# State-space mixer: x transpositions and next decay products issued before the diagonal block in TensorE's first unit of each chunk

## What was changed

In the first unit of each chunk (s = 0), the four x transpositions of the next chunk and the two decay products go from behind the diagonal block to ahead of it, with their waits. The chunk sums (L336) stay behind it. In the units s = 1 to 3 the decay products stay where they were, and no other engine's stream is edited.

```diff
--- before.py
+++ after.py
@@ -293,6 +293,18 @@
                 q, s = m // 4, m % 4
                 n = 16 * i + m
                 c = 4 * i + q
+                if inside(i, 4, q + 1, CHUNKS) and s == 0:
+                    t0 = in_ring(c + 1)
+                    pe.wait_ge(final, 16 * ((c + 1) // 4) + 4)
+                    if c < 0:
+                        pe.wait_ge(rest_ready, TILES)
+                        pe.wait_ge(rows_in, 32)
+                    wait(pe, state_ready, 8 * (c + 1))
+                    for k in range(4):
+                        mm = nc.tensor.transpose(ps_turn[:, k * P:(k + 1) * P], xbc[:, k, t0:t0 + P], ident[:])
+                    mm.then_inc(xt_done, 1)
+                if s == 0:
+                    next_decay(i, m)
                 if inside(i, 4, q, CHUNKS):
 
                     pe.wait_ge(g_ready, n + 1)
@@ -320,15 +332,6 @@
                     grp = (c + 1) // 4
                     sl = (q + 1) % 2
                     if s == 0:
-                        pe.wait_ge(final, 16 * grp + 4)
-                        if c < 0:
-                            pe.wait_ge(rest_ready, TILES)
-                            pe.wait_ge(rows_in, 32)
-                        wait(pe, state_ready, 8 * (c + 1))
-                        for k in range(4):
-                            mm = nc.tensor.transpose(ps_turn[:, k * P:(k + 1) * P], xbc[:, k, tok], ident[:])
-                        mm.then_inc(xt_done, 1)
-
                         if inside(i, 4, q, CHUNKS):
                             pe.wait_ge(stage_read, n + 1)
                         wait(pe, cb_ready, 2 * (c + 1))
@@ -348,17 +351,8 @@
                         pe.wait_ge(state_ready, 8 * (c + 1) + 4)
                         from_state(t0, 1)
                         to_state(1)
-                if inside(i, 16, m + 2, UNITS):
-                    k = ((m + 2) // 2) % 2
-                    if s % 2 == 0:
-                        pe.wait_ge(parts_in[k], 144 * ((n + 2) // 4 + 1))
-
-                    wait(pe, exp_done, n + 2)
-                    for t in range(2):
-                        g = 2 * (s % 2) + t
-                        mm = nc.tensor.matmul(ps_decay[:, t, :], stat[:, k, g, :], mov[:, k, g * 512:(g + 1) * 512],
-                                              start=True, stop=True)
-                    mm.then_inc(decay_done, 1)
+                if s > 0:
+                    next_decay(i, m)
                 if inside(i, 4, q + 1, CHUNKS) and s in (1, 2):
 
                     t0 = in_ring(c + 1)
@@ -435,6 +429,21 @@
                         col = (2 * (s % 2) + t) * P
                         mm = nc.tensor.transpose(ps_diag[:, col:col + P], turned_y[:, m % 2, t], ident[:])
                     mm.then_inc(diag_done, 1)
+
+            def next_decay(i, m):
+
+                n, s = 16 * i + m, m % 4
+                if inside(i, 16, m + 2, UNITS):
+                    k = ((m + 2) // 2) % 2
+                    if s % 2 == 0:
+                        pe.wait_ge(parts_in[k], 144 * ((n + 2) // 4 + 1))
+
+                    wait(pe, exp_done, n + 2)
+                    for t in range(2):
+                        g = 2 * (s % 2) + t
+                        mm = nc.tensor.matmul(ps_decay[:, t, :], stat[:, k, g, :], mov[:, k, g * 512:(g + 1) * 512],
+                                              start=True, stop=True)
+                    mm.then_inc(decay_done, 1)
 
             def scores(t0, odd):
 
```

## The program it belongs to

```python
D_MODEL = 256; D_INNER = 512; D_STATE = 64
N_QK_HEADS = 8; N_V_HEADS = 64; CHUNK = 128; KSIZE = 4
...
xBCzA = jnp.einsum('bld,ed->ble', input_, in_proj_w)
...
y = jax.lax.conv_general_dilated(xt, conv1d_weight, (1,), [(KSIZE - 1, 0)], ...)
xBC = jax.nn.silu(jnp.transpose(y + conv1d_bias[None, :, None], (0, 2, 1)))
...
A_cum = jnp.cumsum(A, axis=-1)
Lm = jnp.exp(segsum(A))
Y_diag = jnp.einsum('bcshn,bczhn,bhcsz,bczhp->bcshp', Cm, Bm, Lm, X)
decay_states = jnp.exp(A_cum[..., -1:] - A_cum)
states = jnp.einsum('bcshn,bhcs,bcshp->bchpn', Bm, decay_states, X)
...
Y_off = jnp.einsum('bcshn,bchpn,bhcs->bcshp', Cm, states, state_decay_out)
...
out = jnp.einsum('bld,ed->ble', yf * jax.nn.silu(z + z_bias), out_proj_w)
```

## The kernel as it stood

| | value |
|---|---|
| median of 3 runs | 792.79 us (790.04 to 795.07) |
| the profiled execution's own time | 794.08 us |
| its span, slowest core | 792.3 us |
| busy over the span | PE 640.5, DVE 575.4, ACT 364.4, POOL 344.7 us |
| busy in the stretch 200 to 250 us | PE 41.99, DVE 47.01, ACT 27.46, POOL 31.83 us |
| granted TensorE clock in that stretch | 0.90 |
| x transpositions (L329), first and last start | 68.9 and 406.1 us |

### Profiler output for the unedited kernel

One profiled execution on the slowest core, in us unless ns is written; L12 is line 12 of the kernel. 1 busy time (PEld: TensorE's weight loads), 2 busy tenths in 40 slices (PEclk: granted clock), 3 DMA queues, 4 the chain that ended last, 5 costly groups with the idle time before them and its releaser, 6 DMA issues. The chain is left out here.

```text
span 792.3 us, 14350 instructions; the slowest of 8 cores (779.0 to 792.3 us)
## 1 busy us (share of the span) xinstructions
PE 640.5 (81%) x5258; PEld 506.0 (64%) x5258; DVE 575.4 (73%) x1165; ACT 364.4 (46%) x649; POOL 344.7 (44%) x303
## 2 busy tenths in 40 slices
PE   5657988999698998988887279987996867498992
PEld 5545766667566776766654258876896744367882
DVE  3974899958999699987685397765986567545555
ACT  4744665556466665556542044432774401241220
POOL 4842655465655665556876040000543315212231
PEclk9975988989799998899998579997997878588998
DMA  8101000000000000003000410004231000000000
GB/s 257 63 7 31 6 10 13 13 11 12 4 14 12 12 14 6 11 13 133 15 14 16 128 48 1 1 1 139 93 120 30 2 1 1 5 1 0 1 1 27
DMA packets 32325, 25.48 MB, mean 32 GB/s; under 512 B 16264, under 2 KB 27972, under 8 KB 32256
## 3 DMA queue, kind: packets, MB, share of 16 engines
q1 hardware_dynamic: 30640, 22.97, 10.0%
q10 hardware_dynamic: 1616, 1.61, 0.6%
HBM read 23.24 MB, written 1.31 MB: 31 GB/s over the span
## 5 line engine op out<-in xcount | busy, mean ns | idle before, releaser
L711 POOL TENSOR_TENSOR mix_decay<-mix_decay,mix_cb 128x512 f32<-128x512 f32 x128 | 170.9, 1358 | 44.9 <-ACT mix_cb L574 25.9
L788 DVE SCALAR_TENSOR_TENSOR mix_xbc<-mix_ps_proj,keep_small,mix_xbc 128x512 f32<-128x512 f32 x144 | 108.0, 750 | 12.3 <-ACT mix_xbc L601 8.1
L567 ACT ACTIVATE mix_decay<-mix_ps_decay 128x1024 f32<-128x1024 f32 x64 | 65.7, 1026 | 46.5 <-PE mix_ps_decay L359 44.7
L74 PE MATMUL mix_ps_proj<-keep_x_hi,keep_w_hi 128*128 128x512 f32 x128 | 66.0, 516 | 11.2 <-DVE mix_xbc L788 8.5
L312 PE MATMUL mix_ps_misc<-mix_decay,mix_x_blocks 128*32 128x128 f32 x1024 | 43.7, 291 | 33.3 <-DVE all_u L844 25.2
L867 DVE TENSOR_TENSOR mix_state<-mix_state,mix_sums 64x256 f32<-64x256 f32 x64 | 45.6, 712 | 17.7 <-PE mix_ps_off L454 16.3
L808 DVE SCALAR_TENSOR_TENSOR mix_xbc<-mix_th,mix_xbc 128x512 f32<-128x512 f32 x48 | 51.0, 1062 | 8.7 <-ACT mix_th L583 8.7
L76 PE MATMUL mix_ps_proj<-keep_x_hi,keep_w_lo 128*128 128x512 f32 x128 | 56.2, 439 | 0.0
L75 PE MATMUL mix_ps_proj<-keep_x_lo,keep_w_hi 128*128 128x512 f32 x128 | 55.9, 437 | 0.0
L312 PEld LDWEIGHTS mix_ps_misc<-mix_decay,mix_x_blocks 128*32 128x32 f32 x1024 | 25.8, 113 | 46.1 <-issue 36.9
L601 ACT ACTIVATE mix_xbc<-mix_ps_proj,keep_small 128x512 f32<-128x512 f32 x48 | 37.3, 777 | 31.1 <-PE mix_ps_proj L76 31.1
(11 more groups left out here) (403 smaller groups left out, 1900.5 us busy)
## 6 DMA issues: line engine op xcount, KB each, us to landing
sum_gu_raw<-w_gate_up SPq DMA_DIRECT2D x8, 512.0 KB, 4.4
keep_mov<-parts_scratch SPq DMA_DIRECT2D x192, 4.0 KB
all_u<-x_groups SPq DMA_DIRECT2D x4, 512.0 KB, 9.4
mix_xbc<-w_proj SPq DMA_DIRECT2D x4, 512.0 KB, 10.2
mix_x_res<-x SPq DMA_DIRECT2D x16, 128.0 KB, 2.0
sum_d_raw<-w_down SPq DMA_DIRECT2D x8, 256.0 KB, 4.9
keep_stat<-parts_scratch SPq DMA_DIRECT2D x96, 8.0 KB
mix_xbc<-w1T SPq DMA_DIRECT2D x1, 768.0 KB, 5.9
```

What stands on the lines that cost most here:

```text
L74: nc.tensor.matmul(out, l_hi, r_hi, start=first, stop=False)
L567: nc.scalar.activation(decay[:, m % 2], ps_decay[:], ACT.Exp).then_inc(exp_done, 1)
L711: mm = nc.gpsimd.tensor_tensor(d4[:, t], d4[:, t], cb[:, sc % 2, g:g + 1, :].broadcast_to([P, 8, Q]), ALU.mult)
L788: mm = nc.vector.scalar_tensor_tensor(to, ps_proj[:, tile % 2], conv_w[:, j, 3 - d:4 - d], to, ALU.mult, ALU.add)
```

## On the chip

Run time went down by 1.6%.

The changed kernel takes 782.84 us, median of 4 runs (779.42 to 783.9), against 793.26 us (790.04 to 795.07) for the kernel before on the same chip: ratio 0.984, 95% interval 0.9805 to 0.9875. The change makes it 1.6% faster.

A forecast was written before the change was run, and what follows sets the result against it. The prediction took VectorE as the tightest engine of the mixer's chunk loop, busy 47.01 of 50 us. It summed 792.8 - 12 (waits) + 2 (eviction) - 3 (clock) to about 780 us, 769 to 791 in 8 of 10 cases.

The forecast's parts named there:

- The place: Mixer's chunk loop, where TensorE stands still ahead of the diagonal block until VectorE's residual addition, 13 times, 24.7 us in all.
- The step that failed: Behind the residual addition: some 1.7 us less TensorE work brings sums, exponentials and tanh 1 to 1.8 us earlier.
- 14.9 us of waits: VectorE's waits over the mixer's loop: 8.0 us for the sums and 6.9 us for the tanh; four fifths counted as gain.
- The unit picked to price the gain: Traced unit at low clock: transpositions 1.12 us, decay products 1.06; ScalarE's exponential waited 0.47 us, VectorE 1.11 until the tanh.
- The term that was mis-sized: TensorE resting less ahead of the unit may see the low clock for less time, worth perhaps 3 us.
- 12 us for the order: Mixer's loop: gain from VectorE no longer waiting for sums and tanh, four fifths of 14.9 us.
- The cost: Diagonal block's eviction exposed ahead of the sums: about 0.3 us in 15 chunks, mostly within slack, 2 us.
- The way to a slower kernel: Chunks with TensorE's gap under 1.3 us: later diagonal block, 0.8 us lost in 16 chunks, 805 us; over 1% slower: 0.07.

## Review

### Why the prediction came true in its time and not in its reasons

The forecast was 780 us (769 to 791) and faster; measured were 782.84 us. A chunk below is the loop from one of VectorE's residual additions to the next; in convolution chunks VectorE is busy 21 us and more, in the three gate chunks, whose projected tiles need no convolution taps, about 15 us. The place was right, and so was the base of it: TensorE stood idle for VectorE ahead of each chunk's first diagonal block, 24.7 us in all, and the transpositions and decay products can run in that gap.

**The main cause, as the runs show it.** It is TensorE's granted clock, and only in second place the work taken out of TensorE's queue behind the residual addition; what the runs pin down of that is a race between VectorE and GpSimd. First, a filled gap keeps the clock up in the convolution chunks: with unused copies of the transpositions and decay products in the gap, and all of the real work still behind it, the kernel took 787.2 us against 794.05 us (ratio 0.9917), and convolution chunks that took 24.6 us at a granted clock of 0.86 took 21.9 us at 1.00. Second, the moved work brings a tanh 0.2 us earlier, and in a gate chunk at full clock VectorE's gating product then starts just ahead of a GpSimd product instead of 0.09 us behind it, takes 0.73 instead of 1.74 us, and the chunk takes 20.9 instead of 22.1 us. Copies in the gap and a wait that lets VectorE go first in all three gate chunks, with nothing moved, took 783.82 us (ratio 0.9828), as much as the whole change (0.984); but they won the race in 24 of 24 gate chunks on the eight cores, where the change won it in 11.

For the change's own profiled run that gives this: the loop lost 9.4 us, 4.9 of them in three convolution chunks and 3.8 in the three gate chunks. A race won is worth 1.2 us in the second chunk and 0.8 us in the tenth (20.2 against 20.9 us, both at 0.92), so the 11 that were won come to about 1.5 us per core, an estimate. The other 2.3 us of the gate chunks came with a different granted clock, and how much of them is the clock and how much the order is not shown.

**The step that failed** was that the moved work brings sums, exponentials and tanh 1 to 1.8 us earlier and that VectorE gets about 12 of its 14.9 us of waits back by it. At full clock the tanh came 0.2 us earlier: the chunk sums start 1.81 us behind the residual addition in both kernels, because they wait until the diagonal block is evicted, and the transpositions had stood in just that pause. VectorE's waits fell to 8.5 us, by 6.4. With the copies, where nothing had been taken away behind, they fell on the traced core to 10.3 us (6.7 + 3.6). And a convolution chunk at full clock took 21.87 us before and 21.88 us after: VectorE is busy 21.08 us of it, and the few waits left there don't shorten with the order. The unit picked to price the gain ran at the low clock (transpositions 1.12 us there, 0.66 us in full-clock chunks of the same trace), so it charged to the order what the clock had mostly caused. At the low clock the step is right in kind and small: with the decay products alone ahead, convolution chunks at 0.86 took 24.1 to 24.3 us, against 24.4 to 24.8 before.

**The term that was mis-sized** was the clock, taken at 3 us. Three convolution chunks alone gave 4.9 us of the loop's 9.4 (71.7 to 66.9 us), of which the decay products' 0.4 us in the 11 that still ran at 0.92 or 0.93 are about 0.5 (an estimate), and filling the gap without moving anything gave 794.05 - 787.2 = 6.9 us. So 12 us for the order were far too many and 3 us for the clock too few; that they add up to a time so near the measured one is luck. The Trainium skill's page "TensorE: Matmul & The Clock Gate", in "Part 1: The HAM clock gate", says that "the default state is throttled, and activity releases the throttle"; adding unused work to TensorE and seeing 0.86 become 1.00 in the convolution chunks agrees with it. The gate chunks don't follow so simply: with the same unused work five of eight cores ran the sixth chunk at 0.86, in 25.1 us, where before it took 22.6 to 23.2.

**The cost** counted for the eviction that the transpositions used to hide, 2 us, does appear as a wait, 0.5 us each time and 7.5 us in all. It doesn't lengthen the full-clock convolution chunks, but it is what keeps the sums from coming earlier.

**The way to a slower kernel**, 0.8 us lost in each of 16 chunks to a later diagonal block (805 us), was priced too high. With TensorE waiting for the residual addition first and then doing all of the moved work ahead of the diagonal block, such a chunk took 22.1 instead of 21.9 us and the kernel 795.12 us (ratio 1.0007).

**What was not foreseen** is the race. The page before shows the gating product (L808) at a mean of 1062 ns, the page after at 984 ns, the minimum being 0.68 us in both. Its mean hid different forms, alone and behind GpSimd. The Trainium skill's page "SBUF — State Buffer", in "Who interferes with whom", says that a VectorE instruction with two SBUF inputs contends with a GpSimd instruction that reads SBUF. The gating product has both inputs in SBUF, and the traces agree: 0.73 us when it went first, 1.74 us when it went second. By its length the product costs 1.0 us, and GpSimd's waits with nothing moved gave a full-clock chunk 1.0 (22.1 to 21.1 us); the change gave it 1.2, and the tanh that is 0.2 us earlier fits the rest. What this frees is ScalarE, whose following tanh waited 1.86 us for the gating product before and 0.86 us after. Moving only the transpositions or only the decay products left GpSimd first in the second chunk, and that at 22.1 us at full clock, so this part of the gain came with both pieces or not at all.

How the gain divides in the timed runs is not known closer than the intervals: 0.9917 (0.9889 to 0.9944) for the filled gap, 0.984 (0.9805 to 0.9875) for all. What decides which chunk meets the low clock stays open: twice as many copied transpositions ahead did not shorten the loop further.

### What to carry to other kernels

Before an order change is priced from a unit of the trace, compare units of the same kind at the same granted clock; if their lengths agree between the kernels, the order gives nothing at that clock and the difference in time is the clock's. Then ask of each step that is to come earlier what else it waits for: here the sums waited for an eviction, and taking away what filled that wait brought them forward by nothing. Work that needn't wait belongs in TensorE's gap, but test with unused copies whether it pays for being moved or merely for keeping the engine busy. Where VectorE and GpSimd start within 0.1 us of each other on SBUF operands, look which goes first, on every core and in every chunk, and try to let the one on the critical path go first by a wait on the right instruction: here three waits belonged to it, and the same waits one product earlier cost 1.4%.

### What the hardware showed beyond that

- A granted clock of 0.86 over a convolution chunk cost 2.7 us (24.6 against 21.9) in the kernel before; 0.93 cost 1.2 and 1.4 us there and 0.9 us in the changed kernel (22.8). In the kernel before, seven of eight cores ran the first chunk at 0.86; with copies in the gap, all eight ran it at 1.00.
- The gap alone doesn't decide. In the kernel before, ahead of the diagonal block at 256.02 us TensorE had stood idle 2.26 us and the block still took 0.65 us, while at 325.38 us it had stood idle 1.90 us and took 0.83.
- Cores with the same instructions and shapes drew different chunks: before, the ninth ran at 0.86 on four cores and at 1.00 on four.
